# Expert slots of a routed layer: a quarter of the position one-hots and the token rows on ScalarE, and a new order of the small steps

### What is the reference?

```python
logits = xn @ router_w
probs = jax.nn.softmax(logits, axis=-1)
topv, topi = jax.lax.top_k(probs, K)                 # K = 2
topv = topv / jnp.sum(topv, axis=-1, keepdims=True)
comb = jnp.sum(jax.nn.one_hot(topi, E, dtype=xn.dtype) * topv[..., None], axis=1)
out = jnp.zeros_like(xf)
for e in range(E):
    out = out + comb[:, e:e + 1] * _swiglu(xn, gate_up_w[e], down_w[e])
out = out + _swiglu(xn, shared_gate_up_w, shared_down_w)

def _swiglu(x, gu_w, dn_w):
    gate, up = jnp.split(x @ gu_w, 2, axis=-1)
    gate = jnp.clip(gate, -10.0, 10.0)
    return jax.nn.silu(gate) * up @ dn_w
```

### Which lines change?

Five things are done. ScalarE makes the token rows of `B1` (a copy with a scale) and the last 8 of the 32 blocks of `A1`, these as Relu(1 - |position - slot|): eight Abs activations of 128 columns with a bias, and one Relu over all of them. VectorE makes one small tensor more for it (the negated slots). The matmuls take blocks 0 to 15, then ScalarE's 24 to 31, then 16 to 23. The weights of the pairs are worked out ahead of the places, and the last two steps of the expert numbers behind the row numbers. ScalarE loads the silu table right behind the Exp, and the silu of the shared chunks 2 and 3 stands ahead of the copies of the expert weights.

```diff
--- before.py
+++ after.py
@@ -2719,6 +2719,18 @@
                 ac.wait_ge(*self.second)
                 ac.activation(e2[:], e2[:], ACT.Exp).then_inc(*router_act.up())
                 seconds.append(router_act.at())
+                ac_silu_table()
+
+            def ac_token_rows():
+
+                ac.wait_ge(*hot_set[0])
+                ac.activation(B1[:, :, 1, :], hot[:], ACT.Copy, scale=token[:]).then_inc(*router_act.up())
+                for i in BY_SCALAR:
+                    ac.activation(A1[:, i, :], at_p[:], ACT.Abs, bias=slot[:, i:i + 1]).then_inc(*router_act.up())
+                ac.wait_ge(*router_act.at())
+                ac.activation(A1[:, BY_SCALAR.start:BY_SCALAR.stop, :], A1[:, BY_SCALAR.start:BY_SCALAR.stop, :],
+                              ACT.Relu, bias=ones[:, 0:1], scale=-1.0).then_inc(*router_act.up())
+                return router_act.at()
 
             def ve_weights():
 
@@ -2784,6 +2796,8 @@
                 ve.wait_ge(*route.at())
                 ve.tensor_copy(tileb[:], post[:]).then_inc(*route.up())
                 ve.tensor_copy(posb[:], sloti[:]).then_inc(*route.up())
+                ve.tensor_scalar(slot[:, BY_SCALAR.start:], sloti[:, BY_SCALAR.start:], -1.0, None, ALU.mult).then_inc(
+                    *route.up())
 
             def ve_one_hots():
 
@@ -2793,34 +2807,39 @@
                 ve.tensor_tensor(hot[:], wide(tileb[:]), tileb_j[:, None, :].to_broadcast([P, 2 * NT, NTILE]),
                                  ALU.is_equal).then_inc(*route.up())
                 ve.wait_ge(*route.at())
+                hot_set.append(route.at())
                 ve.tensor_tensor(B1[:, :, 0, :], hot[:], wide(iplus[:]), ALU.mult).then_inc(*route.up())
-                ve.tensor_scalar(B1[:, :, 1, :], hot[:], token[:], None, ALU.mult).then_inc(*route.up())
                 marks, n = [], 8
-                for q in range(0, 2 * NT, n):
+                for q in range(0, BY_SCALAR.start, n):
                     ve.tensor_tensor(A1[:, q:q + n, :], posb[:, q:q + n, None].to_broadcast([P, n, P]),
                                      at_p[:, None, :].to_broadcast([P, n, P]), ALU.is_equal).then_inc(*route.up())
                     marks += [route.at()] * n
                 return marks
 
-            def ve_expert_of():
+            def ve_past_tiles():
                 ve.wait_ge(*route.at())
                 ve.tensor_scalar(end[:], end[:], float(P), None, ALU.mult).then_inc(*route.up())
                 ve.wait_ge(*route.at())
                 ve.tensor_tensor(past[:], at_t[:, :, None].to_broadcast([P, NTILE, E]),
                                  end[:][:, None, :].to_broadcast([P, NTILE, E]), ALU.is_ge).then_inc(*route.up())
-                ve.wait_ge(*route.at())
+                return route.at()
+
+            def ve_expert_of(past_set):
+                ve.wait_ge(*past_set)
                 ve.tensor_reduce(eidf[:], past[:], AX_X, ALU.add).then_inc(*route.up())
                 ve.wait_ge(*route.at())
                 ve.tensor_scalar(eid[:], eidf[:], float(E - 1), None, ALU.min).then_inc(*route.up())
                 return route.at()
 
-            def pe_slots(marks, bank):
+            def pe_slots(marks, by_scalar, bank):
 
                 wait_from(pe, *bank.open)
-                for i in range(2 * NT):
-                    pe.wait_ge(*marks[i])
+                pe.wait_ge(*token_rows)
+                order = [*range(0, 16), *BY_SCALAR, *range(16, BY_SCALAR.start)]
+                for i in order:
+                    pe.wait_ge(*(by_scalar if i in BY_SCALAR else marks[i]))
                     mm = pe.matmul(bank.ps[:, 0:2 * NTILE], A1[:, i, :], B1[:, i].rearrange("p a j -> p (a j)"),
-                                   start=(i == 0), stop=(i == 2 * NT - 1))
+                                   start=(i == order[0]), stop=(i == order[-1]))
                 mm.then_inc(bank.full[0], 1)
 
             def ve_rows(bank):
@@ -2895,7 +2914,8 @@
 
 
 
-            shared_done, shared_silu, seconds = {}, {}, []
+            shared_done, shared_silu, seconds, hot_set = {}, {}, [], []
+            BY_SCALAR = range(3 * NT // 2, 2 * NT)
             logits = [ring.take(b) for b in range(NB)]
             gates = {c: ring.take(i) for c, i in ((0, 2), (1, 3))}
             ups = {c: ring.take(i) for c, i in ((0, 5), (1, 6))}
@@ -2943,14 +2963,17 @@
             banks = [ring.take(c) for c in range(NC)]
             for c in (0, 1):
                 pe_shared_down(c, banks[c])
-            ve_places(counts)
             ve_weights()
             sp_weights()
+            ve_places(counts)
             marks = ve_one_hots()
+            by_scalar = ac_token_rows()
+            token_rows = (by_scalar[0], by_scalar[1] - len(BY_SCALAR) - 1)
             slots = ring.take(7)
-            pe_slots(marks, slots)
-            experts_known = ve_expert_of()
+            pe_slots(marks, by_scalar, slots)
+            past_set = ve_past_tiles()
             rows_from, rows_to = ve_rows(slots)
+            experts_known = ve_expert_of(past_set)
             for c in (2, 3):
                 ve_shared_clip(c, gates[c])
             pre.close()
@@ -3065,6 +3088,8 @@
             def ve_add_shared(c):
                 added[c] = self.ve_out(self.X, c, banks[c])
 
+            for c in (2, 3):
+                ac_shared_silu(c, gates[c].left)
             for engine in (ac, ve):
                 engine.wait_ge(*experts_known)
                 engine.wait_ge(*w_in.at())
@@ -3076,8 +3101,6 @@
             po.wait_ge(*rows_to)
             po.wait_ge(*y_zero.at())
             ac_weights(0)
-            for c in (2, 3):
-                ac_shared_silu(c, gates[c].left)
             for c in (2, 3):
                 ve_shared_hidden(c, ups[c])
             tail_known = ve_tail_shift()
```

### What did one profiled run look like?

One profiled execution on the slowest core, in us unless ns is written; L12 is line 12 of the kernel. 1 busy time (PEld: TensorE's weight loads), 2 busy tenths in 40 slices (PEclk: granted clock), 3 DMA queues, 4 the chain that ended last, 5 costly groups with the idle time before them and its releaser, 6 DMA issues. The chain is left out here.

```text
span 1101.9 us, 21377 instructions
## 1 busy us (share of the span) xinstructions
PE 1022.4 (93%) x7821; PEld 641.6 (58%) x7821; DVE 971.3 (88%) x1308; ACT 819.3 (74%) x1596; POOL 521.1 (47%) x488
## 2 busy tenths in 40 slices
PE   6899999999999978989999998899999996779997
PEld 3122222222222334468998885458888884479997
DVE  5999999999996688979999997889999999888885
ACT  4289999999999646978888853988888871348761
POOL 4501401010101342037898993028999995147773
PEclk9679999999999998799999999899999998779999
DMA  4230101000000542108999990107999994912223
GB/s 116 70 94 17 31 16 30 18 24 24 17 2 2 136 96 41 59 6 198 241 249 226 224 233 1 58 5 174 221 245 240 217 254 145 266 53 74 71 73 127
DMA packets 60328, 121.04 MB, mean 110 GB/s; under 512 B 15486, under 2 KB 28798, under 8 KB 59968
## 3 DMA queue, kind: packets, MB, share of 16 engines
q0 software_dynamic: 15440, 52.66, 24.0%
q1 hardware_dynamic: 43170, 64.98, 19.0%
q10 hardware_dynamic: 1614, 2.04, 0.6%
HBM read 58.02 MB, written 13.19 MB: 65 GB/s over the span
## 5 line engine op out<-in xcount | busy, mean ns | idle before, releaser
L2315 PEld LDWEIGHTS m_pair<-filter_w,delta_x_t 128*128 128x128 f32 x2560 | 294.0, 192 | 43.2 <-issue 43.2
L2315 PE MATMUL m_pair<-filter_w,delta_x_t 128*128 128x112 f32 (+3 forms) x2560 | 298.6, 276 | 9.6 <-DVE h_t L2342 3.3
L571 DVE TENSOR_REDUCE neg_max<-max_ps 128x1 f32<-128x1024 f32 x256 | 292.9, 1210 | 10.1 <-PE max_ps L560 9.8
L688 ACT ACTIVATE exp_scores<-score_k 128x512 f32<-128x512 f32 x512 | 274.0, 600 | 15.7 <-PE score_k L680 8.3
L2291 ACT ACTIVATE decay<-delta,a_log 128x1024 f32<-128x1024 f32 x128 | 145.8, 1142 | 49.9 <-DVE normed L2342 29.5
L560 PE MATMUL max_ps<-k_rows,q_rows 48*128 48x512 bf16 x512 | 166.3, 403 | 6.5 <-DVE neg_max L571 5.6
L2283 ACT ACTIVATE filter_w<-filter,b_t 128x112 f32<-128x112 f32 (+1 forms) x576 | 167.4, 375 | 0.0
L708 PE MATMUL score_k<-exp_scores,v_cols 128*32 128x256 f32 x2048 | 164.1, 394 | 0.0
L680 PE MATMUL score_k<-q_rows,k_rows 51*128 51x512 bf16 x512 | 162.8, 389 | 0.0
L580 POOL CAST neg_max_parts<-neg_max 128x16 bf16<-128x16 f32 x16 | 3.1, 196 | 233.2 <-DVE neg_max L571 233.2
L560 PEld LDWEIGHTS max_ps<-k_rows,q_rows 48*128 48x128 bf16 x512 | 29.8, 95 | 119.6 <-DVE neg_max L571 91.4
(11 more groups left out here) (346 smaller groups left out, 1731.7 us busy)
## 6 DMA issues: line engine op xcount, KB each, us to landing
c_row<-c_rows SPq DMA_DIRECT2D x64, 512.0 KB, 6.4
x_inner<-normed POOLq DMA_DIRECT2D x16, 512.0 KB, 6.8
delta_x<-mod_memory POOLq DMA_DIRECT2D x15, 512.0 KB, 9.2
delta_x<-x_inner POOLq DMA_DIRECT2D x15, 512.0 KB, 8.6
x_inner<-h_t POOLq DMA_DIRECT2D x14, 512.0 KB, 5.7
mod_memory<-h_t POOLq DMA_DIRECT2D x14, 512.0 KB, 9.5
mod_memory<-normed POOLq DMA_DIRECT2D x12, 512.0 KB, 9.1
gate_up_all<-in_gate_up_w SPq DMA_DIRECT2D x8, 512.0 KB, 7.4
```

Of the source, the lines that this page charges most:

```text
L571: ve.tensor_reduce(nm[leg % 2][:, 4 * j + qt:4 * j + qt + 1], mps[:, bank:bank + 2, :].rearrange("p a q -> p (a q)"), AX_X, ALU.max, negat ...
L688: ac.activation(pt[a % 4][:, HEADS[r % 4], :], eps[:, bank, :], ACT.Exp, scale=SC).then_inc(*exped.up())
L2315: mm = pe.matmul(vps[blk][:, lo:hi], self.duT[b][:, c, blk * P:(blk + 1) * P], wf[g % 3][:, lo:hi], start=True, stop=True)
```

### How long did it take before?

| | |
|---|---|
| median of 3 runs | 1099.05 us (1098.5 to 1104.31) |
| the profiled execution: its own time, its span | 1103.25 us, 1101.9 us |
| TensorE busy, share of the span | 93% |
| VectorE, ScalarE, GpSimd busy | 88%, 74%, 47% |
| TensorE busy, 958 to 973 us, granted clock | 3.60 us of 15, 0.60 |
| TensorE busy, 973 to 985 us, granted clock | 11.89 us of 12, 0.79 |
| TensorE busy, 985 to 1080 us, granted clock | all of it, 1.00 |
| ScalarE, an activation of 128x16 (f32) | 0.22 us |
| ScalarE, an activation of 128x512 (f32) | 0.63 us |
| first matmul of the shared expert's down product for chunk 2 (line 2888) | starts at 973.04 us |
| gathers of rows, from issue to landing | 2.7 us median |

### Faster or slower?

The kernel needs nearly the same time, 0.33% less.

| | before | after |
|---|---|---|
| median of 22 runs each | 1101.24 us | 1097.54 us |
| ratio after / before | | 0.9967, 95% interval 0.9954 to 0.998 |
| span of the profiled execution | 1101.9 us | 1096.8 us |
| TensorE, VectorE, ScalarE busy | 93%, 88%, 74% | 93%, 89%, 75% |

The ratio is 3.6 us (0.0033 x 1101.24), with 2.2 to 5.1 us as its interval. The spans of the two profiles lie 5.1 us apart, but 2.2 us of that arose before the changed part began: the sum of the masks (`mask_both`), the last step that both kernels have alike, starts at 952.58 us in the old profile and at 950.40 in the new one. So the changed part is better read as a stretch, from the start of `mask_both` to the first matmul of the shared expert's down product for chunk 2.

What follows compares the result with a forecast made beforehand. Between router and first expert tile a serial chain on VectorE, then ScalarE, was taken to bound the kernel, behind it TensorE to the end. Savings 2.1 + 1.6 = 3.7 us gave 1095.4 us; 8 chances in 10 for 1092.6 to 1098.2.

Steps and rivals of the forecast that it cites:

- The silu of the shared expert ahead of the copies of the expert weights: Shared silu, started at 971.47 us behind gate-up copy and table load: its input could be there at about 969.9; saves 1.6 us.
- ScalarE's share of the one-hots: VectorE before the first expert tile: token rows (0.45 us) and one of four one-hot blocks (1.14 us) leave, some 0.1 comes in.
- The weights of the pairs in VectorE's wait for the counts: VectorE, 958.18 to 958.79 us: the weights' 0.61 us move into its 0.80 us wait for the counts.
- That ScalarE is not late: ScalarE's token rows, eight Abs and Relu take 3.9 us against VectorE's 1.46 + 3.4; TensorE takes its block third, about when ready.
- That the early load of the silu table has a part in the silu's 1.6 us: ScalarE ahead of the shared silu: with the 1.28 us table loaded early and the silu ahead of the copies, 1.6 us go.
- That the gathers start 2.7 us sooner: Gathers ahead of the expert tiles: 2.1 us, plus expert numbers (about 0.7 us) going behind the row numbers; start some 2.7 sooner.
- the way to a loss that the forecast named: Costlier small Abs, plus the extra wait meeting a late gather or longer lower TensorE clock: time 1100 us; slower 0.03.
- the first half: In the way to a loss: ScalarE's small Abs cost twice as much as the 1.6 us estimated for eight.
- the second: In the way to a loss: the extra wait meets a late gather, or a longer stretch of TensorE at its lower clock.

### Why was the prediction right, and where its steps missed?

The forecast was 1095.4 us, 3.65 us less than the 1099.05 us that stood before it; measured were 3.6 us less (ratio 0.9967, 0.9954 to 0.998). The median itself, 1097.54 us, is 2.1 us above the forecast and near the upper end of its range (1092.6 to 1098.2): the 1099.05 us were the median of 3 runs, and 22 runs of the same kernel gave 1101.24. The main cause is the shorter chain between the router and the first expert tile. Timed in the profiles from the sum of the masks (`mask_both`), a step that the change does not touch, to the first matmul of the shared expert's down product for chunk 2, that stretch fell from 20.46 to 17.38 us, 3.08 us. TensorE, the limit from there on, kept it: from the first gate matmul of the tiles to the end the kernel took 124.86 us before and 125.02 after, and between 124.56 and 125.43 in eight profiles. The half microsecond between 3.08 and 3.6 lies inside the interval of the ratio, 2.2 to 5.1 us.

Where the 3.08 us come from:

- The silu of the shared expert ahead of the copies of the expert weights, 1.51 us. With all the one-hots and the token rows back on VectorE and everything else changed, the second piece of the stretch, from VectorE's first tile one-hots (`in_tile`) to that down matmul, took 12.74 us, where the kernel before took 14.25. It was forecast at 1.6. This difference also holds the new place of the expert numbers, which was not taken out together with it.
- ScalarE's share of the one-hots, 1.08 us of that piece (12.74 to 11.66), and 0.99 when VectorE's extra small tensor, the negated slots, is charged to it. It was forecast at 1.5 (0.45 and 1.14 us off VectorE, 0.1 on).
- The weights of the pairs in VectorE's wait for the counts, 0.57 us: with them alone put back behind the places the stretch took 17.95 us in place of 17.38. It was forecast at 0.61.

These make 1.51 + 0.99 + 0.57 = 3.07 us.

Steps of the forecast that missed:

1. That ScalarE is not late. The forecast took 3.9 us for the token rows, eight Abs and the Relu, going by the 1.06 us of a 1024-column activation, and let 1.5 us of VectorE's relief through. ScalarE took 4.85 us (957.62 to 962.47): eight Abs of 128 columns took 0.385 us each and started 0.29 us apart, 2.34 us in place of 1.6. A rate taken from a long instruction leaves out what each short one costs. The trace of the old kernel had rows of that size, earlier in the kernel, nine activations of 128 columns in 2.62 us, each with one operand of a value per partition, as the Abs have (here a scale, there the bias):

```profile
899.14 2.62 ACT L2283 ACTIVATE filter_w<-filter,b_t 128x128 f32<-128x128 f32 x9
```

The Trainium skill ("ScalarE: Activation LUTs", section "What ACT_TABLE_LOAD costs") gives 280 ns + 0.833 ns a column for an activation with a bias operand, and an overlap of some 93 ns: as an estimate 0.387 us and 0.29 us here, and the trace agrees with 0.385 and 0.29. ScalarE ended together with VectorE (962.47 and 962.48), so TensorE had 16 of the 32 slot matmuls to do at the end, 1.22 us, and taking ScalarE's blocks third won nothing; VectorE waited 0.58 us for them. That wait is why 1.5 us off VectorE were worth 1.0. With the Abs and the Relu ahead of the token rows the wait was 0.15 us and the stretch 0.42 us shorter, so at least that much was ScalarE's lateness.

2. That the early load of the silu table has a part in the silu's 1.6 us. It is worth nothing here: without it, and with the silu still ahead of the copies, the stretch took 17.38 us, the same. The table load of 1.28 us then ran by itself behind the Relu, at 964.48, 3.7 us ahead of the silu, in time that ScalarE was idle. In the old kernel it stood in the chain because the gate-up copy, which had to wait for the expert numbers, stood ahead of it and of the silu; what the early load alone would have done there was not run.

3. That the gathers start 2.7 us sooner, with the expert numbers behind the row numbers. Counted from the sum of the masks, the first gather began 17.29 us later before and 15.16 after: 2.1 us sooner, the rest being the 0.58 us wait. The gathers did not set TensorE's start in either kernel: the first landed at about 972.6 us before and 968.4 after, and TensorE turned to it at 974.91 and 969.65, behind half of the down product. For the chain to the down product the move was a loss: in the old order these 0.66 us fill that very wait, and with them put back ahead of the row numbers the piece from `in_tile` on took 11.12 us in place of 11.66. In that run the 0.54 us were given back before the first gate matmul, since the store of the weights to memory held the first gather up by some 1.0 us, to 968.26 us. So whether the old order would be the better one to the end is open.

So the mechanism was right and the terms were off in size: the stretch gave 0.6 us less than the 3.7 forecast, 0.5 of them by ScalarE's share (step 1), and the whole kernel about half a microsecond more than the stretch explains, which the runs cannot tell from scatter. That 3.65 forecast and 3.6 measured lie so close is luck. Of the way to a loss that the forecast named, the first half came in part (the Abs took 2.34 us in place of 1.6) and the second did not: no gather kept TensorE waiting, and from the down product to the first gate matmul both kernels took 4.00 us.

The steps also do not simply add. With the silu put back behind the copy (and the early load gone) the stretch grew by 2.65 us, more than the 1.51 us above. The copy then waits for the expert numbers, which now come behind the row numbers, and it starts 0.91 us after them; the old kernel had the same 0.91 us, with the row numbers running beside it. Without the silu step, ScalarE's share and the new order would have won nothing in the piece from `in_tile` on: 14.31 us beside 14.25 before. So without it only the weights' 0.57 us are left of the 3 us.

### What carries over to other kernels?

Before work goes to a second engine, cost its short instructions by a row of their own size, and look at who consumes the last block: if both engines end together, the consumer gets both last blocks at once. Work that depends on nothing late (here Abs and Relu, the silu) goes ahead of work that waits for a late value; an instruction that waits at the head of an engine's queue holds up everything behind it, a table load included (in the old kernel ScalarE idled 17.09 us ahead of the copy, and the load came behind it, at 970.17). When a gain is a third of a percent of the kernel and its runs scatter by 0.8%, time the stretch from a step that the change leaves alone.

### What did the runs show of the hardware?

- A table load does not wait with the activation it is for. With the early load left out it ran at 964.48 us, right behind the previous activation, and the silu's input came at 968.2. The Trainium skill ("ScalarE: Activation LUTs", "Table-load gate") puts the load right before its activation; that holds for the order of the instructions, and the trace shows that the wait stands behind the load. Between the load of the silu table at 949.85 us and the silu at 966.21 the changed kernel ran a Copy, eight Abs and a Relu without a further load. The Trainium skill (the same page, "Table sets: the hidden batching unit") has such cheap functions in every set, and the trace agrees.
- A transfer issued sooner does not land sooner by as much. The two 8 KB stores of the weights took 5.8 us to land when issued at 958.8 us (before), 10.8 us when issued at 951.3 (after), and 13.6 us in the run that held up the gather (from 952.6). Counted from the sum of the masks the changed kernel issued them 5.3 us sooner, and they landed some 0.3 to 0.5 us sooner. In all three the second 1 MB store of zeroed rows, issued before them, was still on its way; it landed at about 962.5, 960.0 and 963.8 us, and the last of the weights 3 to 4 us behind it.
- The kernel came to the changed part at different times: `mask_both` started between 946.78 us and 954.41 us in the eight profiles, 7.6 us apart. From there to the end of the span the kernel before took 149.3 us and the changed one 146.4.
- From the last VectorE step of the expert numbers to the start of the ScalarE copy that reads one passed 0.91 us, in the kernel before and in the run with the silu put back behind the copy, the two in which ScalarE had nothing else to do in between.
